# Weighing tokens before the expert products in one stage of a model kernel: gate rows spread by a selection product, expert sums kept in one PSUM bank

## The chip, the cores and the metric

The kernel runs on the eight cores of one Trainium2 chip. Each core works on one of two batch elements and computes it alone up to the last stage; the cores do not talk to each other. Time is device microseconds of the slowest core, as the median of runs. A profile records one execution; times inside it are microseconds from the first instruction of the slowest core, here core 5.

PE is the matrix engine, with a sequence of weight loads (PEld) beside its products; DVE, ACT and POOL are the vector, scalar and general engines; SP issues loads.

## The reference

The model has six parts in a row: two convolution-like layers, an attention with an expert layer, and an attention with a long filter. The change is in the expert layer. For each of 4096 tokens of 128 channels:

```python
router_probs = jax.nn.softmax(x @ router_w + router_b, axis=-1)
top_p, top_i = jax.lax.top_k(router_probs, 2)
top_p = top_p / jnp.sum(top_p, axis=-1, keepdims=True)
expert_out = jnp.einsum('bnd,edc->bnec', x, expert_w) + expert_b
gathered = jnp.take_along_axis(expert_out, top_i[..., None], axis=2)
return jnp.einsum('bnk,bnkc->bnc', top_p, gathered)
```

Here x is the layer-normed token, expert_w has eight matrices of 128x128, and the result is added to the token. All eight experts are computed for every token, and six of the eight gates are zero.

## The kernel before

Stages run one after the other; each is one or more blocks of five instruction queues, one an engine, written out in order and tied by semaphores. At the end of a block all engines meet, and the next block starts after that. The order of every queue is the order of the code.

Channels lie on the 128 partitions, tokens along the free axis: X holds the running sum and XN the normed tokens. `experts_l2` has two blocks. The first loads the weights and runs LayerNorm over eight chunks of 512 tokens (`layer_norm_in`: PE means and variances L299 and L304, DVE centring L332 and scaling L339, POOL squares L312, ACT logarithm and exponential). The second is the main part, over 32 tiles of 128 tokens:

- Routing (`route`, L1242): PE multiplies each of eight tiles with the router weights, so that the eight logits of a token stand on the token's partition. DVE chooses (`choose`, L1343 to L1366): the two largest, their places, two gates. Eight tiles, a group, are chosen at once; there are four groups.
- Expert products (`experts`, L1257): with a tile as weights, PE makes all eight experts' outputs for it, 1024 columns, tokens on partitions. Tokens and expert matrices are split into a high and a low fp32r part (ACT L1311 and L1314, POOL L1298 and L1295), and three of the four products are summed, so six instructions of 512 columns a tile.
- Weighing (`weigh`, L1375): DVE multiplies the 1024 columns with the gates. POOL adds halves (L1306), DVE quarters (L1381), and PE adds the last two (`combine`, L1271) while it turns channels back to the partitions by a product with the identity.
- Biases: the gates of a group are turned (`turn`, L1248), copied by ACT (L1320), and multiplied with a 64-row arrangement of the biases (L1268).
- DVE adds the finished chunk to X (L1387).

An fp32 product is two instructions on PE, an fp32r product one. Other stages matter below only as price tags: in the scan stage, L2409, L2434 and L2472 are fp32 products of 512 columns, and L2443 spreads a row over all partitions by a product with a selection matrix of 104 rows.

## Time and profile before

| what | us |
|---|---|
| median of 3 runs | 2724.88 (2722.69 to 2730.05) |
| the profiled execution, its own time | 2705.98 |
| its span on the slowest core | 2704.2 |
| LayerNorm of the stage, from its start to the main part | 20.4 (1315.99 to 1336.42) |
| main part, first routing product to last addition | 113.3 (1336.42 to 1449.74) |
| busy in the main part: PE, DVE, POOL, ACT | 98.3, 77.0, 54.8, 7.1 |

The profiled execution is 18.9 us shorter than the median of the runs without a profile; differences inside it are carried over to the median as they are. Busy time of PE is modelled: passes overlap, and a short standstill between two products doesn't show as idle. What a product costs is therefore read from the distance of starts. The shape of a PE row, as 64*128, gives rows and columns of the weights; what follows is the moving side.

### The profile page before, as it was taken

To read this page: it belongs to the slowest core of one execution; us is meant where nothing else is said; L and a number is where in the kernel's file an instruction comes from. 1 tells how busy PE (TensorE), PEld (TensorE's weight loads), DVE (VectorE), ACT (ScalarE), POOL (GpSimd) and SP (SyncE) were. 2 spreads that over 40 slices of the span, in tenths; PEclk is the share of its full clock that TensorE was granted. 3 is DMA by queue.
4 is the path that set the end of the run, shared out by engine and by line. 5 is a ranking of instruction groups with operands and counts; after the bars stand their busy time and mean duration, and the time that the engine had idled before them with its cause. 6 is when DMAs were issued, how large, how long until landed. Compare 5 with 4: busy or idle time off the path is not lost. (4 is left out here: it accounts for less than half of the span.)

```text
span 2704.2 us, 38942 instructions; the slowest of 8 cores (2681.7 to 2704.2 us)
## 1 busy us (share of the span) xinstructions
PE 2330.2 (86%) x13169; PEld 1248.6 (46%) x13169; DVE 1985.0 (73%) x3774; ACT 1499.2 (55%) x2763; POOL 824.5 (30%) x610
## 2 busy tenths in 40 slices
PE   4989966778877779999889699999999999976898
PEld 3766742233333226777565333333333333323665
DVE  6767765899999977777567578788888877645443
ACT  4877853555555535667503045556666676633664
POOL 2223231988888860000346110000000000021542
PEclk9999986999999999999889579999999999987999
DMA  3000001222222200000000610000000000125551
GB/s 111 2 2 2 2 16 42 79 79 79 81 93 86 79 23 1 1 1 1 9 1 1 172 38 21 6 26 34 8 25 35 5 3 5 33 94 158 165 160 57
DMA packets 60312, 124.06 MB, mean 46 GB/s; under 512 B 10876, under 2 KB 38884, under 8 KB 54436
## 3 DMA queue, kind: packets, MB, share of 16 engines
q1 hardware_dynamic: 59396, 110.89, 13.7%
q0 software_dynamic: 720, 10.68, 1.0%
q8 instruction: 107, 1.75, 0.3%
q14 instruction: 89, 0.73, 0.1%
HBM read 94.87 MB, written 23.27 MB: 44 GB/s over the span
## 5 line engine op out<-in xcount | busy, mean ns | idle before, releaser
L830 DVE TENSOR_REDUCE l3s_part_max<-l3s_max_ps 128x1 f32<-128x512 f32 (+3 forms) x1152 | 674.4, 640 | 186.2 <-PE l3s_max_ps L724 123.3
L814 ACT ACTIVATE l3s_weights<-l3s_exp_ps 128x1024 f32<-128x1024 f32 (+1 forms) x576 | 517.8, 952 | 373.7 <-PE l3s_exp_ps L696 231.4
L2472 PE MATMUL ss_y_ps<-ss_hc,ident 128*128 128x512 f32 x512 | 264.8, 644 | 76.9 <-POOL ss_hc L2589 33.0
L2606 POOL TENSOR_TENSOR ss_drive<-ss_dx,ss_b_row 128x1024 f32<-128x1024 f32 x128 | 313.4, 2467 | 47.3 <-DVE ss_h L2651 45.6
L2651 DVE TENSOR_TENSOR_SCAN ss_h<-ss_decay,ss_state,ss_drive 128x512 f32<-128x512 f32 x256 | 312.6, 1266 | 0.0
L747 PE MATMUL l3s_out_ps<-l3s_weights,l_v_all 128*32 128x512 f32 (+3 forms) x2304 | 302.7, 588 | 0.0
L2538 ACT ACTIVATE ss_decay<-ss_delta,mb_a 128x512 f32<-128x512 f32 x256 | 174.9, 689 | 204.9 <-DVE ss_h L2651 204.8
L602 POOL TENSOR_TENSOR l_part<-l_q,l_k 128x512 f32<-128x512 f32 x8 | 10.2, 1271 | 838.5 <-DMA l_k<-l_ctx 838.5
L724 PE MATMUL l3s_max_ps<-l_k,l_q 48*128 48x512 f32 (+3 forms) x576 | 199.9, 503 | 42.6 <-DMA l_k<-l_part 21.5
L724 PE MATMUL l3s_max_ps<-l_part 48*128 48x512 f32 (+3 forms) x576 | 182.8, 461 | 16.4 <-DVE l3s_part_max L830 11.2
L2472 PEld LDWEIGHTS ss_y_ps<-ss_hc,ident 128*128 128x128 f32 x512 | 98.4, 201 | 193.7 <-issue 76.1
L724 PEld LDWEIGHTS l3s_max_ps<-l_k,l_q 48*128 48x128 f32 x576 | 88.5, 201 | 204.6 <-DVE l3s_part_max L830 158.9
L2096 ACT ACTIVATE na_prob<-na_neg,na_low 128x330 f32<-128x330 f32 x256 | 143.7, 562 | 62.7 <-DVE na_low L2152 62.7
L2152 DVE CUSTOM_DVE_ANT_0 na_neg<-na_s_ps,na_table 128x330 f32<-128x330 f32 x256 | 113.0, 499 | 68.0 <-PE na_s_ps L2024 67.8
L724 PEld LDWEIGHTS l3s_max_ps<-l_part 48*128 48x128 f32 x576 | 78.4, 185 | 181.6 <-DVE l3s_part_max L830 156.8
L1834 DVE TENSOR_TENSOR lf_w_low<-lf_w_ps,lf_w_high 128x512 bf16<-128x512 f32 x128 | 86.3, 690 | 96.1 <-ACT lf_w_high L1822 96.1
L1751 PE MATMUL lf_w_ps<-lf_toep,lf_u 128*128 128x512 f32 x384 | 130.7, 455 | 13.5 <-DMA lf_u<-stu_u_freq 10.4
L1072 DVE CUSTOM_DVE_ANT_0 l2s_prob<-l2s_score_ps,l2s_zero 128x512 f32<-128x512 f32 (+2 forms) x144 | 92.7, 647 | 55.7 <-PE l2s_score_ps L974 39.4
L1037 ACT ACTIVATE l2s_high<-l2s_turned_ps 128x512 fp32r<-128x512 f32 (+2 forms) x144 | 80.7, 560 | 89.5 <-PE l2s_out_ps L1001 84.2
L1736 POOL TENSOR_TENSOR lf_toep<-stu_toep_raw,lf_toep 128x544 fp32r<-128x544 f32 x64 | 86.8, 1358 | 136.3 <-ACT lf_toep L1807 136.0
L974 PE MATMUL l2s_score_ps<-l_k,l_q 128*128 128x512 f32 (+3 forms) x432 | 120.5, 406 | 3.3 <-POOL l2s_ones L1058 2.8
L2661 DVE TENSOR_TENSOR ss_hc<-ss_h,ss_c_ps 128x1024 f32<-128x1024 f32 x96 | 115.4, 1202 | 3.8 <-issue 1.7
(371 smaller groups left out, 4525.4 us busy)
## 6 DMA issues: line engine op xcount, KB each, us to landing
ss_b_row<-ss_rows_dram SPq DMA_DIRECT2D x32, 1024.0 KB, 4.8
stu_toep_raw<-stu_spectra SPq DMA_DIRECT2D x128, 136.0 KB, 3.2
ss_c_row<-ss_rows_dram SPq DMA_DIRECT2D x32, 256.0 KB, 4.9
l_qk<-l_part POOLq DMA_DIRECT2D x4, 2048.0 KB
stu_u_freq<-ot_u_hat SPq DMA_DIRECT2D x32, 256.0 KB, 4.2
lf_u<-stu_u_freq SPq DMA_DIRECT2D x32, 256.0 KB, 3.5
l_ctx<-l3s_out SPq DMA_DIRECT2D x128, 34.0 KB
l_part<-l_qk SPq DMA_DIRECT2D x32, 128.0 KB
```

The lines of the kernel that those rows point to most:

```text
L724: mm = pe.matmul(max_ps[:, g % M_RING, 0:width], q[p % 2][r:r + QROWS, (SB * s + t) * P:(SB * s + t + 1) * P], kk[p % 2][u][r:r + QROWS, c ...
L747: mm = pe.matmul(out_ps[r:r + 32, q0:CH], v_all[:, at:at + 32], weights[:, e % PW_RING, u, q0:CH], start=(j < 2), stop=(j >= SB * s + SB - ...
L814: act.activation(weights[:, e % PW_RING, :, q0:CH], exp_ps[:, e % E_RING, :, q0:CH], ACT.Exp, scale=scale)\
L830: dve.tensor_reduce(part_max[:, u, t, ck:ck + 1], max_ps[:, g % M_RING, 0:width], AX, ALU.max).then_inc(reduced, 1)
L974: mm = pe.matmul(out, q[a][:, rows], kk[b][:, cols], start=(i == 0), stop=(i == 2), skip_group_check=True)
L1751: mm = pe.matmul(w_ps[:, g % W_BANKS, :], u[:, un, f, par, :], toep[tn][:, s % T_RING, :, late:late + OWN_R * NK], start=(un + tn == 0), s ...
L2096: act.activation(prob[:, g % PROB_RING, :], neg[:, h, :], ACT.Exp, scale=-1.0, bias=low[:, h:h + 1], accum_out=total[:, t % RING, h:h + 1] ...
L2472: mm = pe.matmul(y_ps[:, half, :], k["ident"][:, :], hc[:, g % HC_RING, half, :], start=(n == 0), stop=(n == NST - 1), skip_group_check=True)
L2538: act.activation(decay[:, s % A_RING, :], delta[:, g // NST % 2, half, :], ACT.Exp, scale=a[:, half, g % NST:g % NST + 1])\
L2606: pool.tensor_tensor(drive[:, g % U_RING, :, :], dx[:, c % 2, :, :], row, ALU.mult).then_inc(S["driven"], 1)
L2651: dve.tensor_tensor_scan(h[:, g % H_RING, half, :], decay[:, s % A_RING, :], drive[:, g % U_RING, half, :], state[:, g % NST, half:half + ...
L2661: dve.tensor_tensor(hc[:, g % HC_RING, :, :], h[:, g % H_RING, :, :], row, ALU.mult).then_inc(S["weighed"], 1)
```

## The change

The gates move ahead of the expert products. PE turns the gates of a chunk, so that they stand as eight rows of 512 tokens (`turn`); ACT copies them, rounded to fp32r, into rows 0 to 7 of `gate_rows`, and DVE writes what the rounding left into rows 32 to 39 (`low_row`). A product with a selection of these 40 rows (`pick`) spreads the gate of one expert over all 128 partitions (`spread`). DVE multiplies the normed tokens with it (`weigh`, now 512 columns an expert), and PE multiplies the result with the expert's matrix in fp32, all eight experts and then the biases summed in one bank (`expert`, `biases`). The splits of tokens and matrices, POOL's halves, DVE's quarters and the product with the identity are gone. The choice of a group comes in five parts between weighings. Ahead of LayerNorm, POOL clears three buffers instead of one, and DVE casts two blocks of the identity into `pick` once they are cleared; the loads of the biases become two instead of eight.

```diff
+LOW_GATES, SPREAD, SCALED = 32, 3, 4
+ROUTE_AT, CHOOSE_AT, TURN_AT, LOW_AT, ADD_AT = 1, 3, 5, 6, 2
...
-        ew, eb = m.sb("moe_ew", [P, NE, P]), m.sb("moe_eb", [NE * 8, 8, P])
+        eb, pick = m.sb("moe_eb", [LOW_GATES + NE, P]), m.sb("moe_pick", [LOW_GATES + NE, NE, P], F32R)
+        gate_rows = m.sb("moe_gate_rows", [LOW_GATES + NE, 2, CH], F32R)
...
-                sp.wait_ge(cleared, 1)
-                for u in range(8):
-                    sp.dma_start(eb[u * NE:(u + 1) * NE, u, :], dram["L2_ffn_expert_b"]).then_inc(loaded, 16)
+                sp.wait_ge(cleared, 3)
+                for row in (0, LOW_GATES):
+                    sp.dma_start(eb[row:row + NE, :], dram["L2_ffn_expert_b"]).then_inc(loaded, 16)
+                sp.wait_ge(loaded, 6 * 16)
...
-                pool.memset(eb[:, :, :], 0.0).then_inc(cleared, 1)
+                pool.memset(pick[:, :, :].bitcast(F32), 0.0).then_inc(cleared, 1)
+                pool.memset(gate_rows[:, :, :].bitcast(F32), 0.0).then_inc(cleared, 1)
+                pool.memset(eb[:, :], 0.0).then_inc(cleared, 1)
+
+            @block.vector
+            def _(dve):
+                dve.wait_ge(cleared, 3)
+                for row in (0, LOW_GATES):
+                    at = slice(row, row + NE)
+                    dve.tensor_copy(pick[at, :, :], k["ident"][at, at].unsqueeze(2).to_broadcast([NE, NE, P]))
...
+            def turn(n):
+                r = n * SB // G
                 pe.wait_ge(gated, r + 1)
-                pe.matmul(route_ps[0:G * NE, r % 2, P:2 * P], gate[:, r % 2, :, :].rearrange("p g e -> p (g e)"), k["ident"][:, :],
-                          start=True, stop=True).then_inc(turned, 1)
-
-            def experts(t):
-                need(pe, weighed, t - 1)
-                pe.wait_ge(ew_low, 1)
-                pe.wait_ge(x_low, t // SB + 1)
-                for i, j in ((0, 0), (0, 1), (1, 0)):
-                    for n in range(2):
-                        mm = pe.matmul(expert_ps[:, t % 2, n, :], x_part[i][:, t * P:(t + 1) * P], ew_part[j][:, 4 * n:4 * n + 4, :],
-                                       start=(i + j == 0), stop=(i == 1))
-                mm.then_inc(expert_ready, 1)
-
-            def combine(t):
-                r, u = t // G, t % G
-                out = flat_ps[:, t // SB % 2, t % SB * P:(t % SB + 1) * P]
-                if u == 0:
-                    pe.wait_ge(gate_copied, r + 1)
-                if t % SB == 0:
-                    need(pe, added, t // SB - 1)
-                pe.matmul(out, eb[:, u, :], gate_t[:, r % 2, :], start=True, stop=False, skip_group_check=True)
-                pe.wait_ge(quartered, t + 1)
-                for n in range(NE // 4):
-                    mm = pe.matmul(out, quarter[:, t % 2, n, :], k["ident"][:, :], start=False, stop=(n == NE // 4 - 1),
-                                   skip_group_check=True)
-                mm.then_inc(flat, 1)
+                need(pe, row_low, n)
+                for t in range(SB):
+                    mm = pe.matmul(turned_ps[0:NE, t * P:(t + 1) * P], gate[:, r % 2, (n * SB + t) % G, :], k["ident"][:, :],
+                                   start=True, stop=True, skip_group_check=True)
+                mm.then_inc(turned, 1)
...
+            def spread(i):
+                n, e = i // NE, i % NE
+                pe.wait_ge(row_low, n + 1)
+                need(pe, weighed, i - SPREAD + 1)
+                pe.matmul(spread_ps[:, i % SPREAD, :], pick[:, e, :], gate_rows[:, n % 2, :], start=True, stop=True).then_inc(spread_made, 1)
+
+            def expert(i):
+                n, e = i // NE, i % NE
+                if e == 0:
+                    need(pe, added, n - 1)
+                pe.wait_ge(weighed, i + 1)
+                pe.matmul(flat_ps[:, n % 2, :], ew[:, e, :], scaled[:, i % SCALED, :], start=(e == 0), stop=False, skip_group_check=True)\
+                    .then_inc(used, 1)
+
+            def biases(n):
+                pe.matmul(flat_ps[:, n % 2, :], eb[:, :], gate_rows[:, n % 2, :].bitcast(F32), start=False, stop=True, skip_group_check=True)\
+                    .then_inc(flat, 1)
...
+            for i in range(SPREAD):
+                spread(i)
+            for i in range(PRODUCTS):
+                n, e = i // NE, i % NE
+                if i % PER_GROUP == ROUTE_AT and i // PER_GROUP + 1 < GROUPS:
+                    route(i // PER_GROUP + 1)
+                if e == TURN_AT and n + 1 < NCH:
+                    turn(n + 1)
+                expert(i)
+                if i + SPREAD < PRODUCTS:
+                    spread(i + SPREAD)
+                if e == NE - 1:
+                    biases(n)
...
-            act.activation(ew_part[0][:, :, :], ew[:, :, :], ACT.Copy).then_inc(ew_high, 1)
...
+                act.wait_ge(turned, n + 1)
+                need(act, flat, n - 1)
+                act.activation(gate_rows[0:NE, n % 2, :], turned_ps[0:NE, :], ACT.Copy).then_inc(row_high, 1)
...
-            def weigh(t):
-                r, u = t // G, t % G
-                dve.wait_ge(expert_ready, t + 1)
-                need(dve, halved, t - 2)
-                dve.tensor_tensor(scaled[:, t % 3, :, :], expert_ps[:, t % 2, :, :].rearrange("p n (e c) -> p (n e) c", e=NE // 2),
-                                  gate[:, r % 2, u, :].unsqueeze(2).to_broadcast([P, NE, P]), ALU.mult).then_inc(weighed, 1)
-
-            def quarters(t):
-                dve.wait_ge(halved, t + 1)
-                need(dve, flat, t - 1)
-                dve.tensor_tensor(quarter[:, t % 2, :, :], half[:, t % 3, 0:NE // 4, :], half[:, t % 3, NE // 4:NE // 2, :], ALU.add)\
-                   .then_inc(quartered, 1)
...
+            def low_row(n):
+                dve.wait_ge(row_high, n + 1)
+                need(dve, flat, n - 1)
+                dve.tensor_tensor(gate_rows[LOW_GATES:LOW_GATES + NE, n % 2, :], turned_ps[0:NE, :], gate_rows[0:NE, n % 2, :].bitcast(F32),
+                                  ALU.subtract).then_inc(row_low, 1)
+
+            def weigh(i):
+                n = i // NE
+                dve.wait_ge(spread_made, i + 1)
+                need(dve, used, i - SCALED + 1)
+                dve.tensor_tensor(scaled[:, i % SCALED, :], XN[:, n * CH:(n + 1) * CH], spread_ps[:, i % SPREAD, :], ALU.mult)\
+                   .then_inc(weighed, 1)
...
+            for part in range(PARTS):
+                choose(0, part)
+            low_row(0)
+            for i in range(PRODUCTS):
+                n, e = i // NE, i % NE
+                weigh(i)
+                r, at = i // PER_GROUP + 1, i % PER_GROUP - CHOOSE_AT
+                if r < GROUPS and at >= 0 and at % 2 == 0 and at // 2 < PARTS:
+                    choose(r, at // 2)
+                if e == LOW_AT and n + 1 < NCH:
+                    low_row(n + 1)
+                if e == ADD_AT and n:
+                    add(n - 1)
+            add(NCH - 1)
```

On PE, in the loop. Before, a tile's expert products (L1257) are followed by the bias product (L1268) and two sums (L1271), here with a turn (L1248) and a routing (L1242) among them:

```order
L1271 MATMUL moe_flat_ps<-ident,moe_quarter 128x128 x2
L1257 MATMUL moe_expert_ps<-moe_ew_part,moe_x_part 128x512 x6
L1248 MATMUL moe_route_ps<-ident,moe_gate 64x128
L1268 MATMUL moe_flat_ps<-moe_gate_t,moe_eb 128x128
L1271 MATMUL moe_flat_ps<-ident,moe_quarter 128x128 x2
L1257 MATMUL moe_expert_ps<-moe_ew_part,moe_x_part 128x512 x6
L1268 MATMUL moe_flat_ps<-moe_gate_t,moe_eb 128x128
L1271 MATMUL moe_flat_ps<-ident,moe_quarter 128x128 x2
L1257 MATMUL moe_expert_ps<-moe_ew_part,moe_x_part 128x512 x6
L1268 MATMUL moe_flat_ps<-moe_gate_t,moe_eb 128x128
L1271 MATMUL moe_flat_ps<-ident,moe_quarter 128x128 x2
L1242 MATMUL moe_route_ps<-moe_rw,moe_xn 128x8 x8
```

After, expert products (L1274) and spreads (L1267) alternate; this is from the fifth product of a chunk to the first of the next, with the turn (L1259) and the biases (L1278):

```order
L1274 MATMUL moe_flat_ps<-moe_scaled,moe_ew 128x512
L1267 MATMUL moe_spread_ps<-moe_gate_rows,moe_pick 128x512
L1259 MATMUL moe_turned_ps<-ident,moe_gate 8x128 x4
L1274 MATMUL moe_flat_ps<-moe_scaled,moe_ew 128x512
L1267 MATMUL moe_spread_ps<-moe_gate_rows,moe_pick 128x512
L1274 MATMUL moe_flat_ps<-moe_scaled,moe_ew 128x512
L1267 MATMUL moe_spread_ps<-moe_gate_rows,moe_pick 128x512
L1274 MATMUL moe_flat_ps<-moe_scaled,moe_ew 128x512
L1267 MATMUL moe_spread_ps<-moe_gate_rows,moe_pick 128x512
L1278 MATMUL moe_flat_ps<-moe_gate_rows,moe_eb 128x512
L1274 MATMUL moe_flat_ps<-moe_scaled,moe_ew 128x512
L1267 MATMUL moe_spread_ps<-moe_gate_rows,moe_pick 128x512
```

What was six instructions of 512 columns and three short products for 128 tokens is now one product and one spread for an expert's 512 tokens. The turn stands right before an expert product and two places before the first spread that uses it.

On DVE, after the first choice. Before, weighings (L1375) and quarter sums (L1381) stand in turn, and the next choice stands whole among them, from the logits (L1343) on:

```order
L1366 TENSOR_TENSOR moe_gate<-moe_gate,moe_inv 128x64
L1375 TENSOR_TENSOR moe_scaled<-moe_expert_ps,moe_gate 128x1024 x3
L1381 TENSOR_TENSOR moe_quarter<-moe_half 128x256
L1375 TENSOR_TENSOR moe_scaled<-moe_expert_ps,moe_gate 128x1024
L1381 TENSOR_TENSOR moe_quarter<-moe_half 128x256
L1343 TENSOR_TENSOR moe_logits<-moe_route_ps,moe_rb 128x64
L1347 MAX moe_best<-moe_logits 128x8 x8
L1350 TENSOR_TENSOR moe_less<-moe_best 128x8
L1352 MAX_INDEX moe_where<-moe_best,moe_logits 128x8 x8
L1354 CAST moe_wheref<-moe_where 128x64
L1356 TENSOR_SCALAR moe_total<-moe_e 128x8
L1358 RECIPROCAL moe_inv<-moe_total 128x8
```

Now low rows (L1365) follow the first choice, and the parts of the next choice stand between weighings (L1372), with the low rows of the next chunk after its seventh:

```order
L1357 TENSOR_TENSOR moe_gate<-moe_gate,moe_inv 128x64
L1365 TENSOR_TENSOR moe_gate_rows<-moe_turned_ps,moe_gate_rows 8x512
L1372 TENSOR_TENSOR moe_scaled<-moe_xn,moe_spread_ps 128x512 x4
L1329 TENSOR_TENSOR moe_logits<-moe_route_ps,moe_rb 128x64
L1333 MAX moe_best<-moe_logits 128x8 x8
L1336 TENSOR_TENSOR moe_less<-moe_best 128x8
L1372 TENSOR_TENSOR moe_scaled<-moe_xn,moe_spread_ps 128x512 x2
L1339 MAX_INDEX moe_where<-moe_best,moe_logits 128x8 x8
L1341 CAST moe_wheref<-moe_where 128x64
L1372 TENSOR_TENSOR moe_scaled<-moe_xn,moe_spread_ps 128x512
L1365 TENSOR_TENSOR moe_gate_rows<-moe_turned_ps,moe_gate_rows 8x512
L1372 TENSOR_TENSOR moe_scaled<-moe_xn,moe_spread_ps 128x512
```

The low rows stand in the same queue as the weighings, and so do the parts of the choice. In the block before, DVE's two casts into `pick` (L1219 of the changed kernel) stand ahead of its first centring and wait for all three of POOL's clearings, where the centring waited for PE alone.

## Rows read from the trace of the kernel before

**Rows 1.** The page's first line: span of the slowest core.
```profile
span 2704.2 us, 38942 instructions; the slowest of 8 cores (2681.7 to 2704.2 us)
```

**Rows 2.** Busy us and instructions by engine, main part; granted clock.
```profile
core 5: us, PE busy (x) PEld busy (x) DVE busy (x) ACT busy (x) POOL busy (x), PEclk, DMA share, GB/s
...
1336.42:1449.74 113.32, 98.31 (x456) 72.67 (x456) 76.97 (x208) 7.13 (x17) 54.84 (x41) 0.89 0.00 1
```

**Rows 3.** Waits in the loop: who waited for whom, us, times, longest.
```profile
DVE moe_quarter L1381 <- PE moe_flat_ps L1271: 23.1, 18, 3.5
...
PE moe_expert_ps L1257 <- DVE moe_scaled L1375: 12.2, 6, 3.8
```

**Rows 4.** Timeline of PE in LayerNorm: start, us, line, tiles, shape.
```profile
1320.73 1.02 PE L304 MATMUL moe_ln_var<-moe_ln_square,mean_w 128*128 128x512 f32 x2
1321.59 1.02 PE L299 MATMUL moe_ln_mean<-X,mean_w 128*128 128x512 f32 x2
```

**Rows 5.** Timeline of PE, scan stage, weights of 128, 8, 104 rows.
```profile
566.23 1.98 PE L2472 MATMUL ss_y_ps<-ss_hc,ident 128*128 128x512 f32 x4 [1.26 <-DVE ss_hc L2661]
568.15 1.98 PE L2434 MATMUL ss_work_ps<-ss_rows,mb_w_dt 8*128 8x512 f32 x4
570.06 0.50 PE L2443 MATMUL ss_c_ps<-mb_dbl,mb_pick 104*128 104x512 f32 x1
```

**Rows 6.** Timeline of PE in the loop, at full clock.
```profile
1421.98 1.64 PE L1257 MATMUL moe_expert_ps<-moe_ew_part,moe_x_part 128*128 128x512 f32 x6
1423.55 0.43 PE L1248 MATMUL moe_route_ps<-ident,moe_gate 128*64 128x128 f32 x2
1423.91 0.49 PE L1268 MATMUL moe_flat_ps<-moe_gate_t,moe_eb 64*128 64x128 f32 x2
1424.33 0.38 PE L1271 MATMUL moe_flat_ps<-ident,moe_quarter 128*128 128x128 f32 x1
```

**Rows 7.** Timeline of PE in the scan stage, selection by 104 rows.
```profile
708.46 1.88 PE L2409 MATMUL ss_work_ps<-mb_xn,mb_w_conv 128*128 128x512 f32 x4
709.77 0.80 PE L2443 MATMUL ss_c_ps<-mb_dbl,mb_pick 104*128 104x512 f32 x1
710.41 1.88 PE L2472 MATMUL ss_y_ps<-ss_hc,ident 128*128 128x512 f32 x4
```

**Rows 8.** Timeline of PE, one routing at full clock.
```profile
1348.87 1.85 PE L1242 MATMUL moe_route_ps<-moe_rw,moe_xn 128*128 128x8 f32 x16
```

**Rows 9.** Timeline: ACT copies 512 PSUM columns; first turn, its copy.
```profile
1311.88 0.60 ACT L1041 ACTIVATE l2s_row<-l2s_score_ps 128x512 f32<-128x512 f32 x1 [2.63 <-PE l2s_score_ps L1007]
...
1346.69 0.69 PE L1248 MATMUL moe_route_ps<-ident,moe_gate 128*64 128x128 f32 x2
...
1347.42 0.27 ACT L1320 ACTIVATE moe_gate_t<-moe_route_ps 64x128 f32<-64x128 f32 x1 [4.89 <-PE moe_route_ps L1248]
```

**Rows 10.** Timeline at LayerNorm's start; group of a cast elsewhere.
```profile
1315.99 0.94 POOL L1206 MEMSET moe_eb<- 64x1024 f32 x1 [1.45 <-POOLq L118]
...
1318.12 0.69 DVE L332 TENSOR_TENSOR moe_xn<-X,moe_ln_mean 128x512 f32<-128x512 f32 x1 [4.92 <-PE moe_ln_mean L299]
...
L2270 DVE CAST mb_pick<-mb_pick_f 104x2048 fp32r<-104x2048 f32 x1 | 1.2, 1227 | 0.9 <-PEq L118 0.9
```

**Rows 11.** Timeline of DVE: first choice begins; third choice, both ends.
```profile
1339.33 0.23 DVE L1343 TENSOR_TENSOR moe_logits<-moe_route_ps,moe_rb 128x64 f32<-128x64 f32 x1 [4.00 <-PE moe_route_ps L1242]
...
1410.05 0.21 DVE L1343 TENSOR_TENSOR moe_logits<-moe_route_ps,moe_rb 128x64 f32<-128x64 f32 x1
...
1413.85 0.22 DVE L1366 TENSOR_TENSOR moe_gate<-moe_gate,moe_inv 128x64 f32<-128x64 f32 x1
```

**Rows 12.** Window at half clock; PE's first expert products in it.
```profile
1337.23:1347.40 10.17, 8.16 (x26) 6.19 (x25) 7.25 (x36) 4.62 (x10) 7.00 (x5) 0.50 0.01 2
...
1341.31 1.62 PE L1257 MATMUL moe_expert_ps<-moe_ew_part,moe_x_part 128*128 128x512 f32 x3 [2.01 <-POOL moe_x_part L1295]
```

**Rows 13.** Group of the weighing in the main part.
```profile
L1375 DVE TENSOR_TENSOR moe_scaled<-moe_expert_ps,moe_gate 128x1024 f32<-128x1024 f32 x32 | 38.9, 1216 | 3.9 <-PE moe_expert_ps L1257 3.1 <-DVE moe_gate L1366 0.6
```

151 lines of the change are left out of this document (53 added, 98 removed).

## Prediction

> **What bounds the kernel now.** I read the page's first line, then the stretches of the stage, then its waits, then the PE engine's own order of time. The stages follow one another: each ends with all engines meeting, so what this stage gains or loses shows in full at the end. The profiled execution's span is 2704.2 us [rows 1], its own time 2705.98. The part of the stage that changes most, from the first routing product to the last addition, takes 113.3 us [rows 2]. In it PE is busy 98.3 us, DVE 77.0, POOL 54.8. The waits say the same: DVE's quarter sums wait 23.1 us for PE, and PE waits 12.2 us for DVE's weighing, in a few long stalls while DVE chooses the gates [rows 3]. So PE sets the pace, and DVE interrupts it at the choices. The question is what PE costs per token afterwards; DVE and POOL have room.
>
> One thing in the rows has to be seen before anything is priced. A product that follows one with the same shape of weights (rows*columns in the row) starts on time: LayerNorm passes of 512 columns stand 0.86 us per pair (1320.73 to 1321.59) [rows 4]. Where the weights change between 128 rows and few rows, each change costs about 0.20 us more. In the scan stage four 128-row passes from 566.23 are followed by four 8-row passes at 568.15 and a 104-row product at 570.06 [rows 5]: 1.92 and 1.91 us for four passes that cost 1.72 at 0.43 each. In this stage the pair of 64-row bias passes takes 0.42 (1423.91 to 1424.33) [rows 6], where two passes of 128 columns, a quarter of 512, would take 2 x 0.43/4 = 0.22. But the scan's selection by 104 rows, placed between 128-row products, costs nothing extra: the last of four passes from 708.46 starts 3 x 0.43 later, at 709.75, and the next product at 710.41, so 0.43 for the pass and 0.23 for the selection [rows 7].
>
> **The change, part by part.** The new selection has 40 rows of weights, and so has the new bias product (32 plus 8). The expert product has 128. They alternate, so PE changes shape twice for each of the 64 products, 128 times; before it was twice per 128-token tile, 64 times, plus the turns. The 40-row case is not in the trace. From below it costs 0 (as the 104 rows of [rows 7]), from above 0.20 (as 8 rows in [rows 5] and 64 in [rows 6]). I take 0.20, since 40 lies between 8 and 64, and the built program gives these products the same part of the array as the 64-row bias (64x128), where the 104-row one has 128x128. The Trainium skill (TensorEngine Tiling (Array Packing), Tiling Modes) says that changing the tiling mode, not just the tile, drains TensorE; by that rule alone the change pays a drain at each alternation, and the sum below is what the rule gives with the trace's price. That rule the trace bears out at 8 and 64 rows.
>
> Of the 0.20, about half falls before the new shape's first pass and half after it, as its weights are not loaded ahead. So in the loop:
> - one spread: 0.23 + 0.20 = 0.42 (rounded); one expert product: two fp32 passes of 0.43 plus 0.20 = 1.05. 64 experts and the 61 spreads that lie in the loop: 67.2 + 25.6 = 92.8 us.
> - eight bias products, each behind a spread of its own shape: 8 x 0.86 = 6.9.
> - seven turns in the loop, each now four products of eight columns: the first pair 0.36 as the present turn (1423.55 to 1423.91) [rows 6], three more at 0.22, and 0.1 for the way back to the experts: 1.1, so 7.7.
> - three routings of 16 passes, 1.85 each by their row [rows 8]; its last 0.05 or so overlaps: 5.4.
> - a new wait. The turn for the next chunk stands before expert product 5 (counted from 0), the first spread of that chunk behind it. Between them run ACT's copy of 512 columns (0.60 [rows 9]), DVE's low rows (0.69, as a 128x512 subtraction with PSUM [rows 10]) and four hand-overs (0.04 from the turn to its copy [rows 9], up to 0.1) with the turn's way out, some 1.7 us, while PE has one product of 1.05 and 0.15 of the turn's end. PE stands still for 0.5, seven times: 3.5. Behind the waiting spread stand experts 6 and 7 and the biases, whose inputs are ready; DVE's weighing 7 queues behind the low rows and is done before PE asks.
> - start: routing as before, 2.91 (1336.42 to 1339.33); the choice without POOL's large subtractions beside it, 4.02 (1410.05 to 1414.07 in the third one [rows 11]); the turn at the half clock that holds here [rows 12]: 0.69 for the first pair [rows 9] and three more at 0.43, 2.0; copy 0.60, low rows 0.69, one spread 0.8 (0.43 at half clock and its way out), weighing 0.69, hand-overs 0.3: 12.0 until the first expert product. Before, the first one started 4.9 us in (1341.31 [rows 12]), but there its weighing waited for the choice.
> - the half clock lasts on. Before, it ended at 1347.4, 6 us after dense products began at 1341.31 [rows 12]. Dense work now begins with the spreads at 10.8, so one to two products run at twice their time: 1.4.
> - the end: result out, and one addition of 0.69: 0.9.
>
> Sum: 12.0 + 92.8 + 6.9 + 7.7 + 5.4 + 3.5 + 1.4 + 0.9 = 130.6 us against 113.3, so **+17.3**.
>
> LayerNorm before it: POOL now clears three buffers ahead of its squares. The present clear of 64x1024 takes 0.94 from 1315.99; two such and a small one end at about 1318.0, which POOL has free until 1318.8. But DVE waits for them and casts twice 8x1024 before its first centring (1318.12). A cast of 104x2048 took 1.23 [rows 10]; half of it is 0.61, the weighing of 1024 columns (1.22 [rows 13]) bounds it above. The first centring moves by 1.1 to 2.3. PE has its third mean pass until 1320.73 [rows 4], which hides some 0.5; from there it works without a gap, so the rest stays: 0.4 to 1.9, I take **+1.2**. Six fewer bias loads cost and give nothing: the loads end long before 1336.
>
> DVE: 16 weighings, two additions and two low rows of 0.69 and one choice of 4.0 per 1024 tokens are 17.8 us; PE needs 29.4 for them. POOL's sums and subtractions and ACT's casts go; ACT's copies (eight of 0.60) are not on any path but the wait above. DVE's choices, now in five parts, no longer stop PE: the 12.2 us and the half clocks behind them are gone, and this is already in the sum, as I built it from PE's work alone. The cover for the choices is PE's slowness: at 0.2 less per change PE would need 23 us, still over DVE's 17.8.
>
> Net: +18.5 us. The profiled execution would go from 2705.98 to 2724.5; on the median of 2724.88 this gives **2743**.
>
> **Rivals.**
> 1. *A change of shape costs nothing at 40 rows.* Then a product takes 0.86 + 0.23, and the sum is 12.0 + 69.3 + 6.9 + 6.3 + 5.1 + 4.6 (the wait grows, as its cover is shorter) + 1.0 + 0.9 = 106.1, with LayerNorm 6.0 us less than now: 2719, not slower. For it: the 104-row selection [rows 7]. Against it: every row where the rows fall to 64 or fewer. It decides at 18.5/128 = 0.14 us: a change must cost under 0.06 instead of 0.20 for the kernel not to be slower. Chance 0.12, a third of it over 8 us faster. The Trainium skill (TensorE: Matmul & The Clock Gate, Why this matters for your kernels) has a K=32 product take the same time as a K=128 one; by that alone this rival would hold.
> 2. *Half the price*, when the weights do get loaded ahead: 0.10 x 128 = 12.8 less, 2731. Chance 0.10.
> 3. *The clock stays low.* At half clock a product costs about 2.55 instead of 1.47. If a quarter of the 64 ran so: +17, 2760. For it: the many short gaps, and half clock at the start although PE is busy 8.16 of 10.17 us [rows 12]. Against it: the present main part changes shape at every tile too, and its mean granted clock is 0.89 [rows 2]. Chance 0.08.
>
> **How the numbers follow.** The forecast has 0.70, with a range of its own of 2734 to 2754 (LayerNorm 0.4 to 1.9, the wait 1 to 7, the start plus or minus 3, 10% on the price of a change, and the run's scatter). For 8 in 10 the range must take in half the price and some of the slow clock: 2729 to 2760. A measurement tells 0.3% from no change, 8.2 us. Slower: 0.68 of the forecast, 0.08 and 0.03 of the others, 0.79. Same: 0.17. Faster: 0.04, from the first rival.
>
> **What would show it.** In the new profile: PE rows 40*128 and 128*128 in turn, with about 1.47 us from one expert product to the next (1.09 would mean rival 1); the stage's main part 130 us; PE's idle time once per 512 tokens before a spread, ended by DVE's low rows, near 0.5; DVE busy under 70% of the loop; full clock from some 15 us into it. The first centring of LayerNorm 1.1 to 2.3 us later. I am wrong if alternation is free, or if DVE and not PE ends most waits.

## The result and the profile after

The changed kernel takes 2778.85 us (median) where the kernel before, run beside it, takes 2727.47. The ratio is 1.0167, 95% interval 1.0131 to 1.0204: slower by some 45 us. Some executions of every kernel here take some per cent longer with the cores of one die at a lower clock; the ratios leave them out, as do the two times given for e2_first. The direction was as forecast, but the loss is 2.5 times the 18.5 us of the sum, and the time lies outside the range of 2729 to 2760.

What runs ahead of this stage and behind it is the same code in every kernel here, and between profiled executions and cores it differs by 10 us and more. So I read the stage itself. Its main part (first routing product to last addition) took 113.3 us before [rows 2]. From the profile after, the page's first line is shown here, and then the stretches of the main part on the slowest core, core 4, cut where the granted clock changes. The columns are those of [rows 2]: us, then busy us and instruction count of each of five engines, then the granted clock, where 0.50 is the level of 1.2 GHz and 1.00 that of 2.4 GHz:

```profile
span 2769.7 us, 38663 instructions; the slowest of 8 cores (2733.3 to 2769.7 us)
```

```profile
1339.30:1397.30 58.00, 52.57 (x102) 21.36 (x102) 20.19 (x88) 2.06 (x5) 0.00 (x0) 0.50 0.00 0
1397.70:1404.50 6.80, 6.80 (x23) 2.99 (x23) 3.43 (x5) 0.00 (x0) 0.00 (x0) 1.00 0.01 2
1404.50:1418.20 13.70, 13.70 (x28) 5.28 (x27) 4.40 (x30) 0.00 (x0) 0.00 (x0) 0.50 0.00 0
1418.20:1442.10 23.90, 23.23 (x68) 9.07 (x66) 13.06 (x29) 1.27 (x3) 0.00 (x0) 1.00 0.00 0
1442.10:1455.70 13.60, 13.60 (x22) 4.28 (x21) 5.38 (x30) 0.68 (x2) 0.00 (x0) 0.50 0.01 2
1455.70:1500.10 44.40, 42.92 (x100) 14.62 (x100) 21.44 (x36) 1.17 (x2) 0.00 (x0) 1.00 0.00 0
1339.30:1500.10 160.80, 153.22 (x336) 57.74 (x336) 68.28 (x216) 5.19 (x12) 0.00 (x0) 0.73 0.00 0
```

The main part takes 160.8 us on cores 0 and 4 and 147.4 on the other six. The mean granted clock falls from 0.89 [rows 2] to 0.73: 85.3 us at half clock, in three stretches (54.6 us on the six others, in stretches of 30.7, 10.2 and 13.7). Here and below the time at half clock is that of whole stretches, of which up to 1.2 us lies ahead of the main part. Before it was 23.9 us on five cores and 17.1 on three, in stretches of 10.2 at most; on core 5 the first is the one of [rows 12], and these are the others:

```profile
1357.70:1364.50 6.80, 5.24 (x14) 3.90 (x15) 3.09 (x5) 0.00 (x0) 2.66 (x2) 0.50 0.00 0
1388.40:1391.80 3.40, 3.40 (x9) 2.14 (x9) 1.83 (x3) 0.00 (x0) 2.51 (x2) 0.50 0.00 0
1415.70:1419.10 3.40, 3.40 (x9) 2.15 (x9) 1.88 (x3) 0.00 (x0) 2.55 (x2) 0.51 0.00 0
```

In the profile after, PE counts as busy 153 of 160.8 us, so no share of busy time shows the loss; the clock column does. It also shows where the clock falls: with PE busy throughout, 1.2 us after the routing that starts at 1403.34 and, for the last stretch, 2.5 us after the one at 1439.6. Core 5 falls 2.7 and 2.2 us after its routings. This is the first of these two routings on core 4 in the timeline of PE (start, us, line, tiles, weights, shape, count):

```profile
1402.91 0.50 PE L1267 MATMUL moe_spread_ps<-moe_gate_rows,moe_pick 40*128 40x512 f32 x1
1403.34 2.54 PE L1250 MATMUL moe_route_ps<-moe_rw,moe_xn 128*128 128x8 f32 x16
1405.74 2.06 PE L1274 MATMUL moe_flat_ps<-moe_scaled,moe_ew 128*128 128x512 f32 x2
```

The loop itself follows, in the same view and on the same core, first at half clock, then at full with the next chunk's turn. These are the rows that answer to [rows 6]:

```profile
1360.25 2.07 PE L1274 MATMUL moe_flat_ps<-moe_scaled,moe_ew 128*128 128x512 f32 x2
1362.26 0.79 PE L1267 MATMUL moe_spread_ps<-moe_gate_rows,moe_pick 40*128 40x512 f32 x1
1362.98 2.08 PE L1274 MATMUL moe_flat_ps<-moe_scaled,moe_ew 128*128 128x512 f32 x2
...
1464.28 1.12 PE L1274 MATMUL moe_flat_ps<-moe_scaled,moe_ew 128*128 128x512 f32 x2
1465.34 0.50 PE L1267 MATMUL moe_spread_ps<-moe_gate_rows,moe_pick 40*128 40x512 f32 x1
1465.77 1.12 PE L1274 MATMUL moe_flat_ps<-moe_scaled,moe_ew 128*128 128x512 f32 x2
1466.82 0.49 PE L1267 MATMUL moe_spread_ps<-moe_gate_rows,moe_pick 40*128 40x512 f32 x1
1467.25 1.04 PE L1259 MATMUL moe_turned_ps<-ident,moe_gate 128*8 128x128 f32 x8
1468.22 1.12 PE L1274 MATMUL moe_flat_ps<-moe_scaled,moe_ew 128*128 128x512 f32 x2
1469.68 0.50 PE L1267 MATMUL moe_spread_ps<-moe_gate_rows,moe_pick 40*128 40x512 f32 x1 [0.34 <-DVE moe_gate_rows L1365]
```

From one expert product to the next it is 1.484 us at full clock in the median (here 1464.28 to 1465.77), close to the forecast's 1.47, and 2.73 at half (1360.25 to 1362.98), where the third rival had 2.55. The wait for the low rows is there, 0.34. The waits that answer to [rows 3] have shifted: DVE waits for PE longer than before, and PE hardly waits for DVE (who waited for whom, total us, times, longest):

```profile
DVE moe_scaled L1372 <- PE moe_spread_ps L1267: 49.2, 48, 2.0
...
PE moe_spread_ps L1267 <- DVE moe_gate_rows L1365: 2.7, 5, 1.4
```

The LayerNorm ahead of the main part is shown by the timelines of PE and then DVE after:

```profile
1317.67 3.75 PE L299 MATMUL moe_ln_mean<-X,mean_w 128*128 128x512 f32 x4 [4.19 <-PEq L118]
...
1339.29 3.21 PE L1250 MATMUL moe_route_ps<-moe_rw,moe_xn 128*128 128x8 f32 x16 [4.01 <-PEq L118]
```

```profile
1319.64 1.38 DVE L1219 CAST moe_pick<-ident 8x1024 fp32r<-8x1024 f32 x2 [4.80 <-POOL moe_eb L1212]
1321.03 1.29 DVE L332 TENSOR_TENSOR moe_xn<-X,moe_ln_mean 128x512 f32<-128x512 f32 x2
```

From the first mean pass to the first routing it is 21.6 us; before, with the first mean pass at 1316.03, it was 20.4. That is +1.2.

### The profile page after: what moved, and what is told of

It is laid out like the page before. It is cut to its first block and busy times, and to the rows that moved or that the text cites. A ratio compares the mean times of both kernels' runs of the same rounds, so it can differ in the third digit from the quotient of the medians.

```text
span 2769.7 us, 38663 instructions; the slowest of 8 cores (2733.3 to 2769.7 us)
## 1 busy us (share of the span) xinstructions
PE 2401.0 (87%) x13035; PEld 1245.6 (45%) x13049; DVE 1979.4 (71%) x3784; ACT 1497.3 (54%) x2758; POOL 770.7 (28%) x571
## 5 line engine op out<-in xcount | busy, mean ns | idle before, releaser
L1745 PE MATMUL lf_w_ps<-lf_toep,lf_u 128*128 128x512 f32 x384 | 139.9, 483 | 15.8 <-POOL lf_toep L1730 15.8
```

The source lines that it names most:

```text
L1745: mm = pe.matmul(w_ps[:, g % W_BANKS, :], u[:, un, f, par, :], toep[tn][:, s % T_RING, :, late:late + OWN_R * NK], start=(un + tn == 0), s ...
```

## The experiments

A change of shape means below that PE goes between weights of 128 rows and weights of 64 rows or fewer; 72 and 104 rows beside 128 cost nothing extra (e1_wide, [rows 7]) and are not counted as one. There were two theories at first. **S**: the changes of weight shape cost their 0.2 us each and, with the standstill that each brings, keep the clock low. **R**: the routings and the wait at the start pull the clock down, and shape costs its 0.2 and no more. I read the main part and its time at half clock, over the cores, and give the ratio to the kernel before where one was measured. In the diffs "-" is the changed kernel.

**e1_wide**: the selection and the biases get 72 rows of weights in place of 40, so that the loop has no change of shape left (the weights of its turns have 8 columns, but 128 rows).

```diff
-LOW_GATES, SPREAD, SCALED = 32, 3, 4
+LOW_GATES, SPREAD, SCALED = 64, 3, 4
```

> The low gate rows move from 32 to 64, so the selection and the bias product have 72 rows of weights instead of 40; nothing else changes. After the change, PE went from expert product to expert product in 1.476 us at full clock and 2.727 us at half clock, and stood at half clock for 55 to 85 us of the main part (147.4 us on six cores, 160.8 on two). Theory S: the change of shape costs 0.2 us each time, and the standstills it makes also keep the granted clock low. Then the step falls to about 1.09 us, the clock rises within some 6 us of the first spread and stays, and the main part takes 106 to 112 us, the kernel is within 0.3% of the one before or a little faster. Rival R: the clock is pulled down by the routing bursts and the wait at the start, and shape only costs its 0.2 us. Then the step falls to 1.09, but the half-clock stretches after each routing stay 10 us or longer, and the main part takes 120 to 130 us.

**e2_first**: 40 rows, but all four routings ahead of the loop (with places for all their logits, and the later choices waiting for the last routing).

```diff
...
             route(0)
+            route(1)
             turn(0)
+            for r in range(2, GROUPS):
+                route(r)
...
-                if i % PER_GROUP == ROUTE_AT and i // PER_GROUP + 1 < GROUPS:
-                    route(i // PER_GROUP + 1)
```

> All four routings stand at the beginning of the main part (two ahead of the first turn, two behind it), none in the loop; the 40 rows stay. Theory S: the loop with its changes of shape cannot bring the clock back for long; the first half-clock stretch lasts 30 to 60 us as now, and the main part stays at 140 to 160 us. Rival R: without routing bursts in the loop the clock does not fall again once it is up, and it comes up within some 10 us of the first spread; the main part takes 132 to 138 us. In between, S for the first stretch and R for the later falls: first stretch as now, no later falls, main part 138 to 150 us.

**e3_wide_first**: both edits.

> Both edits: 72 rows, and all routings at the beginning. S and R both expect full clock from some 10 us after the first spread to the end and a step of 1.09 us; main part 105 to 112 us (the routings at half clock cost about 5 us more at the start than in the loop). If it is not faster than with 72 rows alone, the routings in the loop were harmless once the shapes agree (S). If it is faster by 10 us or more, R.

These are the stretches of the main part on core 4, of e1_wide, then of e2_first, then the first one of e3_wide_first (columns as above):

```profile
1333.06:1356.68 23.62, 18.16 (x55) 12.50 (x55) 9.53 (x56) 0.79 (x2) 0.00 (x0) 0.50 0.00 0
1356.68:1445.93 89.25, 86.16 (x283) 43.55 (x282) 57.89 (x162) 4.40 (x10) 0.00 (x0) 1.00 0.00 1
1333.06:1445.93 112.87, 104.32 (x336) 56.05 (x336) 67.41 (x216) 5.20 (x12) 0.00 (x0) 0.90 0.00 0
```

```profile
1333.62:1391.37 57.75, 57.09 (x129) 27.78 (x130) 19.13 (x86) 1.48 (x4) 0.00 (x0) 0.50 0.00 1
1391.37:1480.08 88.71, 85.97 (x209) 29.61 (x207) 48.36 (x130) 3.72 (x8) 0.00 (x0) 1.00 0.00 0
```

```profile
1332.80:1356.41 23.61, 22.95 (x84) 18.32 (x84) 8.50 (x50) 0.80 (x2) 0.00 (x0) 0.50 0.00 0
```

In e1_wide one number in the code takes the main part to 112.9 us on all cores, with half clock for 23.9 at the start alone, and the time to a ratio of 1.0018 (0.9986 to 1.0050): the whole loss is gone. S had 106 to 112, as it took the clock to rise within 6 us of the first spread; it rose 12.7 us after it. The routings are still in the loop, and none pulls the clock down any more. The price of a change of shape follows from the timeline of PE in e1_wide:

```profile
1422.76 1.02 PE L1274 MATMUL moe_flat_ps<-moe_scaled,moe_ew 128*128 128x512 f32 x2
1423.22 0.80 PE L1267 MATMUL moe_spread_ps<-moe_gate_rows,moe_pick 72*128 72x512 f32 x1
...
1424.72 1.02 PE L1274 MATMUL moe_flat_ps<-moe_scaled,moe_ew 128*128 128x512 f32 x2
1425.18 0.80 PE L1267 MATMUL moe_spread_ps<-moe_gate_rows,moe_pick 72*128 72x512 f32 x1
1425.81 1.02 PE L1274 MATMUL moe_flat_ps<-moe_scaled,moe_ew 128*128 128x512 f32 x2
```

It is 1.10 us a product (1424.72 to 1425.81; median 1.102) against 1.484, so 0.19 for each of two changes. The weight loads (PEld) show where this lies, first of an expert in the changed kernel, then of a spread and an expert in e1_wide:

```profile
1465.77 0.30 PEld L1274 LDWEIGHTS moe_flat_ps<-moe_scaled,moe_ew 128*128 128x128 f32 x2 [0.24 <-issue]
...
1425.15 0.19 PEld L1267 LDWEIGHTS moe_spread_ps<-moe_gate_rows,moe_pick 72*128 72x128 f32 x1 [0.24 <-issue]
1425.58 0.43 PEld L1274 LDWEIGHTS moe_flat_ps<-moe_scaled,moe_ew 128*128 128x128 f32 x2 [0.24 <-issue]
```

Behind a change of shape the load starts with its product (both 1465.77); without one it starts 0.23 us ahead of it (1425.58, the product 1425.81). One load takes 0.19 us, as much as a change costs; that the late load is the price is argued from these rows, as no run moved the load alone.

e2_first has no fall behind the start, but a first stretch of 58.0 us (61.4 on two cores), and a main part of 146.4 to 147.5, which is its in-between case; it took 2756.9 and 2759.6 us against a median of 2705.6. e3_wide_first has a main part of 110.3 us, half clock for 23.9 at the start alone, and a ratio of 1.0066 (1.0028 to 1.0103). So with 72 rows it makes 2.6 us whether the routings are in the loop. With 40 rows the later falls are gone when the routings are, but the loop comes up slowly without them too: from the same start, four routings and then the loop, half clock lasts 58.0 us with 40 rows and 23.9 with 72. So far S holds, and R as a cause of its own falls; the routings only tip a loop that changes shape.

**e4_warm**: the changed kernel with five filler products while PE waits for the first choice; **e5_wide_warm**: the same in e1_wide.

```diff
+            for _ in range(5):
+                pe.matmul(flat_ps[:, 0, :], ew[:, 0, :], XN[:, 0:CH], start=True, stop=True, skip_group_check=True)
             turn(0)
```

> As changed, 40 rows, with five extra fp32 expert products of 512 columns on PE while it would wait for the first choice; their result is overwritten by the first real product, so the output stays the same. They fill most of the 4.4 us in which PE stood still. Theory S: at full clock the loop holds its clock (it did at the end, 65 us long), so if the extra products bring the clock up before the first spread, the first stretch of 31 to 58 us at half clock is gone or short, and the main part falls to about 125 to 138 us. Rival R: the routing that follows the second spread pulls the clock down again at once, and the main part stays above 142 us.

> The low rows of the weights moved from row 32 to row 64, so that the selection (72 rows) and the biases have the weight shape of the expert products, and five plain expert products on whatever lies in the buffers while TensorE waits for the first choice; their sums are overwritten. The run with the shape alone (e1_wide) spent 23.9 us at half clock from the start of the main part and none later; its main part took 112.9 us. Theory S (changes of weight shape, with the standstill that each brings, are what lets the clock fall and keeps it low): with the fillers the first half-clock stretch ends before the first expert product, about 7 us long, and with no shape change in the loop nothing pulls it down again, so the 11 us of products that ran at half clock run at full: half of it is won, and the fillers cost about 1; main part 107 to 109 us on every core, and the time 0.1 to 0.3% under the kernel before. Rival R (routing bursts pull the clock down whenever it has just risen): as in the run with fillers and 40 rows (e4_warm), a second half-clock stretch of some 20 us follows the spreads and the routing right behind the start; main part 112 to 117 us, the time 0 to 0.3% above the kernel before.

In e4_warm the main part takes 144.4 us on two cores and 156.2 on the others, ratio 1.0234 (1.0198 to 1.0269). The first stretch shrinks to 6.8 us, but the clock falls again 13.2 to 13.4 us into the main part, before the next routing, for 20.5 us, and once more 1.4 to 1.5 us after the start of the last routing. A warm start doesn't help the 40-row loop: S had 125 to 138. The routing 53.6 us into the main part, at full clock, brings no fall on any core. In e5_wide_warm it takes 113.1 us, ratio 1.0065 (1.0031 to 1.0099), with half clock for 6.8 and then 10.2 us right behind the start. The 72-row loop then loses the clock once more as its expert products begin (behind the waits between turn, spreads and weighing, and 1.9 us ahead of the next routing), and never again. The fillers cost what they won, so in both runs the main part came out as R had it, though the fall at the start was not made by a routing.

**e9_first_warm**: 40 rows, all four routings and then the five fillers ahead of the first turn.

> The changed kernel with 40 rows, all four routings ahead of the loop and ahead of the first turn, and five filler products between them and the turn: TensorE comes warm into a loop that has all 128 changes of shape and no routing in it. Theory S (changes of shape are enough to hold the clock low): half-clock stretches of 30 us and more in the loop although no routing is left in it; main part 130 us or more, the time 1% or more above the kernel before. Rival R (routing bursts and the cold start are what pull the clock down, the shape only its 0.2 us a change): one short half-clock stretch at the start and full clock behind it; first expert product at 14 us, 64 x 1.48 + 6.9 + 7.7 behind it, main part 121 to 126 us, the time 0.4 to 0.6% above.

The first expert product comes only at 23.4 us, as routings and fillers ran at half clock; main part 141.4, ratio 1.0178 (1.0120 to 1.0236). The stretches on core 4, from about the turn on:

```profile
1350.94:1357.77 6.83, 5.13 (x19) 2.29 (x18) 1.65 (x3) 0.59 (x1) 0.00 (x0) 1.00 0.00 0
1357.77:1374.84 17.07, 17.07 (x26) 4.98 (x25) 7.19 (x35) 0.68 (x2) 0.00 (x0) 0.50 0.00 0
1374.84:1475.59 100.75, 98.02 (x237) 33.81 (x236) 55.06 (x146) 3.71 (x8) 0.00 (x0) 1.00 0.00 1
```

The time was what S said, but not for its reason, so that was luck: there is one fall at the start of the loop, as in e5_wide_warm with 72 rows, and then 100 us of alternating shapes at full clock. Once that fall is over, the changes alone don't pull the clock down; the falls later in the loop come only where changes and routings meet.

What is left to tell apart is whether it is the change of shape, the 40 rows (**W**), or any idle time of PE (**D**).

**e7_pairs**: two experts, then two spreads, so half the changes with the same 40-row products.

```diff
-                if i + SPREAD < PRODUCTS:
-                    spread(i + SPREAD)
+                if i % 2 == 1:
+                    for j in (i + SPREAD - 1, i + SPREAD):
+                        if j < PRODUCTS:
+                            spread(j)
```

> The changed kernel with 40 rows, the same products, but two expert products in a row and then two spreads in a row: 64 changes of weight shape in the loop instead of 128, the same routings at the same products. Price alone: a product then takes 1.06 + 0.23 = 1.29 us at full clock in the mean instead of 1.48, less a wait of about 0.1 for the second spread's weighing; 64 products are 8 to 12 us shorter at full clock. Theory S (changes of shape hold the clock low): with half of them the half-clock stretches shrink a lot; main part 110 to 132 us on all cores, the time 0.2 to 1.0% above the kernel before. Rival W (it is the spreads' 40 rows, which count for little, not the changes): stretches at half clock as long as in the changed kernel, 55 to 85 us; main part 135 to 152 us, the time 1.1 to 1.6% above.

**e12_tiny**: e1_wide with a product of 40 rows and 2 columns of zeros behind each spread, which brings the two changes back while spreads and biases keep 72 rows (the buffer of zeros is cleared by POOL and not shown).

```diff
...
+                pe.matmul(flat_ps[:, n % 2, 0:2], eb[0:40, :], none[:, :], start=False, stop=False, skip_group_check=True)
```

> The 72-row kernel (e1_wide) with a tiny product of 40 rows of weights and 2 columns of zeros behind each spread: two changes of weight shape a product are back, while spread and biases keep 72 rows; it adds zero to the sum. Price of shape: e1_wide's 1.10 us a product becomes 1.10 + 2 x 0.20 + 0.05 to 0.2 for the tiny product's two passes. Theory S (the changes of shape tip the clock and hold it low): stretches at half clock behind routings as in the changed kernel, 50 to 90 us in all; main part 145 to 175 us, the time 1.3 to 2.3% above the kernel before. Rival W (the spreads' 40 rows count for little, not the changes): half clock only at the start, about 24 us; main part 132 to 142 us, the time 0.9 to 1.2% above.

These are stretches of e7_pairs, then of e12_tiny, on core 4:

```profile
1332.98:1356.61 23.63, 18.17 (x53) 11.50 (x53) 8.41 (x50) 0.80 (x2) 0.00 (x0) 0.50 0.00 0
...
1380.50:1387.33 6.83, 6.83 (x9) 2.17 (x8) 2.24 (x12) 0.00 (x0) 0.00 (x0) 0.50 0.00 0
1387.33:1458.06 70.73, 70.00 (x199) 27.95 (x197) 40.66 (x112) 3.13 (x7) 0.00 (x0) 1.00 0.00 0
1332.98:1458.06 125.08, 118.89 (x336) 52.20 (x336) 65.33 (x216) 5.19 (x12) 0.00 (x0) 0.88 0.00 0
```

```profile
1328.76:1362.57 33.81, 28.34 (x78) 16.77 (x78) 11.92 (x70) 1.48 (x4) 0.00 (x0) 0.50 0.00 0
1362.57:1386.46 23.89, 23.55 (x88) 12.56 (x88) 12.11 (x25) 0.59 (x1) 0.00 (x0) 1.00 0.00 1
1386.46:1458.14 71.68, 71.68 (x146) 34.17 (x144) 21.90 (x85) 1.96 (x5) 0.00 (x0) 0.50 0.00 0
1328.76:1507.43 178.67, 171.47 (x464) 86.44 (x464) 68.23 (x216) 5.19 (x12) 0.00 (x0) 0.70 0.00 0
```

In e7_pairs the main part takes 125.1 us (122.0 on core 1), 30.7 (23.9) of it at half clock, ratio 1.0048 (1.0015 to 1.0081). Half the changes give nearly the whole clock back, with every 40-row product still there; W had 55 to 85 us. In e12_tiny it takes 169.9 to 190.6 us, 85.3 to 133.1 at half clock, ratio 1.0326 (1.0268 to 1.0385), worse than the changed kernel, with spreads of 72 rows; the long fall starts 2.2 us after a routing at 1384.29. So W has fallen. e12_tiny alone would leave a rival: its added products are also very short, and no run had the same short products with 72 rows.

**e8_paced**, **e13_mid**, **e10_slow**, **e14_long**: e1_wide with extra work on VectorE (PACE of 640, 896, 1280 and 2048), so that PE idles and no shape changes.

```diff
                 weigh(i)
+                dve.tensor_tensor(idle[:, i % 4, :], XN[:, 0:PACE], XN[:, 0:PACE], ALU.mult)
```

> The 72-row kernel (e1_wide, no change of weight shape between spread, expert and biases) with one extra multiplication of 640 elements a row on VectorE behind each weighing, its result unused, so that TensorE stands still for about 0.35 us a product waiting for VectorE, as long as it stood in the two changes of shape. Theory S in its narrow form (the change itself, or the 40 rows) and rival W: half clock only at the start, about 24 us as in e1_wide; with VectorE setting the pace (0.69 + 0.75 + 0.05 a product, and 18 us of choices, low rows and additions) the main part takes 125 to 133 us, the time 0.5 to 0.9% above the kernel before. Theory D (it is TensorE's idle share in the loop that keeps the clock low, whatever the cause of the idle): half clock comes back after routings and lasts 50 us and more in all, as in the changed kernel; main part 135 to 150 us, the time 1.0 to 1.6% above.

> The paced 72-row kernel (e8_paced) with the extra multiplication on VectorE doubled to 1280 elements a row: TensorE has no change of shape in the loop, but stands still for more than 1.1 us a product, far longer in all than in the changed kernel. VectorE sets the pace, about 0.68 + 1.6 a product; main part 170 to 190 us. What counts is the granted clock. Theory S (the changes of shape themselves): one half-clock stretch of about 24 us at the start and none behind it. A mixed theory (idle time and rows together: the share of the time in which TensorE's rows are in use is lowest in the changed kernel, a little higher in e8_paced and e7_pairs): here that share is far lower than in the changed kernel, so half clock for 50 us and more, in stretches after routings or throughout.

> The paced 72-row kernel with an extra multiplication of 896 elements a row: a product is then about 1.6 us apart at full clock instead of 1.10, so TensorE stands still for some 0.5 us a product, more than the 0.38 of the two changes of shape in the changed kernel (e8_paced stood for only 0.23). No change of shape in the loop. Theory S (the changes themselves): half clock for about 24 us at the start and none behind it; main part 135 to 145 us. Theory D (idle time of TensorE, whatever its cause): at least the falls of the changed kernel, one behind each of the two or three routings, 10 to 20 us each; main part up to 150 us.

> The paced 72-row kernel with an extra multiplication of 2048 elements a row: products about 3.2 us apart, so that TensorE, which needs 1.10 us for one at full clock and 2.21 at half, stands still for a third of the time even at half clock (in e10_slow it was nearly never idle at half clock, so its short stretches say little on what holds the clock low). No change of shape in the loop. Theory S: the clock comes back to full again and again, as in e10_slow, stretches at half clock of under 20 us. Theory D: once low it stays low for most of the loop, stretches of 30 us and more. The time says nothing, as VectorE sets the pace: main part 215 to 250 us.

In e8_paced a product comes every 1.33 us, so 0.23 is idle, less than meant; the main part takes 124.1, with half clock for 23.9 at the start alone; ratio 1.0088 (1.0048 to 1.0128). In e13_mid one comes every 1.87 to 1.95 in the median of a core, so some 0.8 is idle, about twice the 0.38 of the changed kernel. Its stretches on core 4 behind the start:

```profile
1359.88:1397.43 37.55, 29.90 (x104) 14.61 (x103) 36.96 (x93) 2.07 (x5) 0.00 (x0) 1.00 0.00 1
1397.43:1400.84 3.41, 3.41 (x6) 1.60 (x5) 3.38 (x8) 0.00 (x0) 0.00 (x0) 0.50 0.00 0
1400.84:1428.15 27.31, 21.47 (x76) 10.55 (x74) 26.86 (x62) 1.38 (x3) 0.00 (x0) 1.00 0.00 0
1428.15:1431.56 3.41, 3.32 (x5) 1.83 (x6) 3.34 (x8) 0.00 (x0) 0.00 (x0) 0.50 0.00 0
```

Idle time alone does bring falls, so S in its strict form is wrong. But they are short (3.4 to 10.2 us, 27 to 38 in all with the start) and tied to no routing (the nearest before 1397.43 began at 1383.9). e10_slow (0.9 to 1.0 idle at full clock, little at half) has 54.6 to 68.3 us at half clock, behind the start in stretches of 3.4 to 17.1; the sum is what its mixed theory had, 50 and more, and S had none behind the start. e14_long kept PE idle at half clock as well, 2.80 us a product where 2.21 would do, so for 0.59, near the 0.52 that the changes cost the changed kernel there (2.73 less 2.21). It has 116 to 133 of its 213 to 215 us at half clock, behind the start in stretches of 3.4 to 10.2 and one that runs past the end (23.9 at most). D's long stretches (30 us and more) didn't come. Idle time tips the clock down, but lets it up again soon; a loop with two changes of shape a product, with no more standstill, stays down for 10 to 99 us.

**e11_best**: 72 rows, the casts moved to DVE's wait for the first routing, the second routing to PE's wait for the first choice.

```diff
-                dve.wait_ge(cleared, 3)
-                for row in (0, LOW_GATES):
...
+            route(1)
             turn(0)
...
```

> What the runs so far point to as the fastest form: 72 rows (no change of shape between spread, expert and biases), the second routing moved into TensorE's wait for the first choice, and the casts of the selection moved out of the LayerNorm to VectorE's wait for the first routing. Every theory: LayerNorm 20.4 instead of 21.5, main part 112.9 less one routing of 1.9 = 110 to 111, so 2 to 4 us less than the kernel before; the time 0 to 0.2% under the kernel before, which can't be told from no change.

LayerNorm takes 20.8 us and the main part 109.6 (111.3 on core 7), 130.4 together, against 133.7 before (20.4 and the 113.3 of [rows 2]); the ratio is 1.0018 (0.9989 to 1.0047), no change that can be told.

## Why the prediction missed: point by point

- **Price of a change of shape: right.** 0.20 forecast, (1.484 - 1.102) / 2 = 0.19 measured; 1.48 us from expert to expert. Rivals 1 and 2 have fallen. The rule of the Trainium skill named there (TensorEngine Tiling (Array Packing), Tiling Modes), that a change of mode drains TensorE, agrees with the price at 40 rows; 72 rows beside 128 pay nothing in e1_wide. The sentence of the Trainium skill that rival 1 names (TensorE: Matmul & The Clock Gate, Why this matters for your kernels) is on a single product; in alternation 40 rows cost 0.38 us a product more than 72.
- **LayerNorm: right.** +1.2 forecast and measured; the first centring came 3.36 us after the first mean pass instead of 2.09, so 1.3 later (1.1 to 2.3 forecast).
- **Start: right.** First expert product 12.1 us into the main part; 12.0 forecast.
- **The new wait: right in kind and near in size.** 0.5 forecast; 0.34 idle at 1469.68, ended by DVE's low rows.
- **Clock: wrong, and this is the whole miss.** The step that failed is the term "the half clock lasts on", sized at "one to two products" and 1.4 us. It carried over from [rows 12] that half clock ends some 6 us after dense work begins, so with full clock from some 15 us into the main part, and had no later falls. Full clock came 31 us in on six cores and 58 on two, and fell twice more on each. On core 4, 85.3 us ran at half clock, 73.6 of it behind the first expert product. Of such time 1 - 1.484/2.73 = 0.456 is lost against full clock, so 33.6 us. The forecast's 130.6 less its 1.4 plus 33.6 gives 162.8; measured 160.8. On the six others 54.6 - 11.8 = 42.8, so 19.5, and 148.7; measured 147.4. So the rest of the sum, as a whole, is within 2 us of what was measured. Even without changes of shape in the loop the term was too small: in e1_wide half clock lasts 11.1 us behind the first expert product, at 2.21 us a product instead of 1.10, so some 5.6 us.
- **Rival 3 named the effect** (0.08, a quarter of the products, 2760), but too small for the slowest core: on core 4, 22 of the 64 products began at half clock, on core 5 13, and the turns, biases and routings between them ran so too. Its argument against was that the kernel before changes shape as well, at a mean clock of 0.89. A mean over a stage with 64 changes in 113 us says little about a loop with 128 in 131. In the runs some 0.8 us of plain idle a product gave short swings of the clock (e13_mid), 0.23 none (e8_paced), and shape changes of 0.38 long stretches. The Trainium skill (TensorE: Matmul & The Clock Gate, A second HAM failure mode: psum-queue depth-cycling) has frequent micro-idles between groups of products, in another kernel, make the clock swing; the runs agree with that as to short swings.

**Shown**: the loss beyond the forecast is half clock; it goes with the changes of shape (e1_wide, and e3_wide_first against e2_first), nearly goes with half of them (e7_pairs), and comes back with them (e12_tiny, with the short products as a rival); with 40 rows no later fall came without routings in the loop (e2_first, e9_first_warm). **Open**: what in a change of shape holds the clock low for longer than as much plain idle; why cores of one run differ (160.8 and 147.4); and when a routing brings a fall, as the one at 53.6 us in e4_warm and the last one in e7_pairs brought none. That falls follow routings by 1.2 to 2.7 us in the changed kernel proves little alone: most of its later falls, and the first later ones in e7_pairs and e12_tiny, end 23.9 us of full clock, and so do falls of the kernel before and of e10_slow with no routing begun in the 12 us ahead of them.

## What to carry to other kernels

Before a product with few rows is put between products of 128 rows, see whether its rows can be laid out over more than 64 rows, as 72 and 104 alternate with 128 at no cost here: one row offset, 32 or 64, decided between 1.0167 and 1.0018. Price each change of shape from the trace, and then ask separately what the granted clock will do: if the new loop stands still in every product, a price per product at full clock is a lower bound. Read the clock by stretches, not as a mean over a stage, and cost the half-clock case with the loop's own step at that level.

## What was not expected of the hardware

- 72 rows alternate with 128 at no cost (1.10 us a product); 40 rows cost 0.19 per change, the time of one weight load, which starts only with its product there.
- With shapes alternating at full clock, a routing (16 products of 8 columns, PE busy throughout) was followed by half clock 1.2 to 2.7 us after it began in the changed kernel, though not at every routing of e4_warm and e7_pairs; in e1_wide, at 72 rows, no routing at full clock was.
- From a start with four routings ahead of the loop, full clock came only after 58.0 us with 40 rows, though PE was busy 57.1 of the 57.8 us of that stretch in the main part (e2_first); with 72 rows it came after 23.9 us (e3_wide_first).
